# Fewer batches of attention maxima ahead of the first score, caught up two per slot, in an AdaLN block with causal attention and mixture of experts

### Which function is being tuned?

```python
x = L0_attn_x                                             # (1, 2048, 512)
sa, ca, ga, sb, cb, gb = (silu(c) @ wmod) split in six    # ga, gb floored at magnitude 0.25
h = layernorm(x) * (1 + ca) + sa
q, k, v = h @ Wqkv.T + b            # 16 heads of 32, rotary on q and k
scores = einsum("bthd,bshd->bhts", q, k * scale)
attn = softmax(scores + causal_mask)                      # over 2048 keys
x = x + ga * einsum("bhts,bshd->bthd", attn, v)
h = layernorm(x) * (1 + cb) + sb
w, sel = routing(h, gate_w)         # 32 experts of 192, top 4, and 16 small ones of 128
x = x + gb * (large(h, w, sel) + 0.05 * small(h, w, sel))
```

### What does the change do?

Four batches of maxima instead of twelve run before the first score. In the first step slots 0 to 7 then make two batches each, the second behind the slot's second pair of scores, and from slot 8 on the order is that of before. The late columns move from `s_bank` to the second half of `o_bank`: two are made while the first operands load, one behind each of the four batches, and two in slot 0. VectorE reads them after its share of slot 0, and the first product with v that writes that half waits for this. In the first step the loads of the next pair's operands, its stacks, the gate weights and the last modulation weights are issued at slots 1, 4, 1 and 7 instead of 0, 0, 1 and 1.

```diff
--- before.py
+++ after.py
@@ -416,6 +416,8 @@
 MASK = -56576.0
 KEEP_P = 8
 LEAD = 24
+LEAD_FIRST = 4
+LATE_AHEAD, LATE_LEAD = 2, 4
 TURN_LAG = 3
 
 
@@ -440,9 +442,10 @@
 ROWS_LAG = 2
 
 
-def batch_at(n):
-
-    return divmod(LEAD // 2 + n, BATCHES)
+def batches_at(n, first):
+
+    done = lambda m: min(LEAD_FIRST + 2 * m, LEAD // 2 + m) if first else LEAD // 2 + m
+    return [divmod(x, BATCHES) for x in range(done(n), done(n + 1))]
 
 
 def rows_of(ahead, b):
@@ -583,7 +586,7 @@
         m_bank = pb("m_bank", [P, 2, 2, CH])
         o_bank = pb("o_bank", [P, 2, CH])
 
-        late = s_bank[:, 1, 0:2 * KT].rearrange("p (i m) -> p i m", i=2)
+        late = o_bank[:, 1, 0:2 * KT].rearrange("p (i m) -> p i m", i=2)
         late_row = s_bank[:, 0]
         tot = s_bank[:, 1, 0:E_N]
         lg = [m_bank[:, b, 0, 0:CH // 4] for b in range(2)]
@@ -721,19 +724,20 @@
                 if st == 2:
                     blank_lists()
                 for n in range(N_S):
-                    ahead, b = batch_at(n)
-                    for to, cq in rows_of(ahead, b):
-                        if not (last and to):
-                            place_max(st + to, (s + to) % 2, cq)
-                    if (ahead, b) == (0, BATCHES - 1) and st + 2 < PAIRS:
-                        sp.wait_ge(s_max[1], (st + 1) * BATCHES)
-                        load_max_operands(st + 2, s, whole, s_ml[s])
-                    if first and n == 0:
+                    for ahead, b in batches_at(n, first):
+                        for to, cq in rows_of(ahead, b):
+                            if not (last and to):
+                                place_max(st + to, (s + to) % 2, cq)
+                        if (ahead, b) == (0, BATCHES - 1) and st + 2 < PAIRS:
+                            sp.wait_ge(s_max[1], (st + 1) * BATCHES)
+                            load_max_operands(st + 2, s, whole, s_ml[s])
+                    if first and n == 1:
                         load_max_operands(1, 1, whole, s_ml[1])
-                        load_stack(1, 1)
-                    if first and n == 1:
                         for a in range(4):
                             sp.dma_start(gate_w[:, :, a], d["gate_t"].rearrange("(k p) e -> p k e", p=P)).then_inc(s_gw, 16)
+                    if first and n == 4:
+                        load_stack(1, 1)
+                    if first and n == 7:
                         sp.dma_start(wmod_gate[:, :, :], d["wmod"].rearrange("(k p) (g n) -> g p k n", p=P, n=D)[GROUPS_2[2]]
                                      ).then_inc(s_lgate, 16)
 
@@ -741,7 +745,7 @@
             sp.wait_ge(s_ml[0], 32)
             load_stack(0, 0)
             load_max_operands(0, 0, slice(half, T), s_ml2)
-            for b in range(LEAD // 2):
+            for b in range(LEAD_FIRST):
                 for cq in rows_before_first_step(b):
                     place_max(0, 0, cq)
             for st in range(PAIRS):
@@ -1079,8 +1083,8 @@
 
 
             def late_columns():
+                dve.wait_ge(s_mod, 2)
                 for i in range(2):
-                    dve.wait_ge(s_mod, i + 1)
                     nc.vector.tensor_scalar(mod_col[:, 2 + i], late[:, i], float(i), None, ALU.add).then_inc(s_modc, 1)
 
             def gate_modulated():
@@ -1130,24 +1134,24 @@
             with nc.allow_low_precision("a count of zero"):
                 nc.vector.memset(count_h[:, :], 0.0).then_inc(s_zc, 1)
             dve.wait_ge(s_zc, 1)
-            for b in range(LEAD // 2):
+            for b in range(LEAD_FIRST):
                 for u in (2 * b, 2 * b + 1):
                     reduce_and_close(0, u)
                 for cq in rows_before_first_step(b):
                     copy_rows(0, cq, True, b)
-            late_columns()
 
             for st in range(PAIRS):
                 first, last = st == 0, st == PAIRS - 1
                 for n in slots_of(first, last):
-                    if n < N_S:
-                        ahead, b = batch_at(n)
+                    for ahead, b in batches_at(n, first) if n < N_S else ():
                         if not (last and ahead):
                             for u in (2 * b, 2 * b + 1):
                                 reduce_and_close(st + ahead, u)
                         for to, cq in rows_of(ahead, b):
                             if not (last and to):
                                 copy_rows(st + to, cq, first and not to, b)
+                    if first and n == 0:
+                        late_columns()
                     if turn_at(n, first) is not None:
                         earlier, c = turn_at(n, first)
                         normalize(st - earlier, c, first and not earlier)
@@ -1260,6 +1264,8 @@
                 else:
                     pe.wait_ge(s_exp, st * N_BLK + 4 * n + 4)
                 if kt == 0:
+                    if first and c == 1:
+                        pe.wait_ge(s_modc, 2)
                     if not (first and c < 2):
                         pe.wait_ge(s_norm, NCH * st + c - 1)
                 for j in range(2):
@@ -1336,17 +1342,17 @@
                 if n == 17:
                     ranks(1)
 
+            pe.wait_ge(s_zero, 1)
+            pe.wait_ge(s_late, 32)
+            for j in range(LATE_AHEAD):
+                late_column(j)
             pe.wait_ge(s_cst, 4)
             pe.wait_ge(s_ml[0], 32)
-            for b in range(LEAD // 2):
+            for b in range(LEAD_FIRST):
                 batch(0, 0, b, True, False)
-                if 2 <= b < 2 + 2 * KT:
-                    if b == 2:
-                        pe.wait_ge(s_late, 32)
-                    late_column(b - 2)
-            pe.wait_ge(s_zero, 1)
+                if b < LATE_LEAD:
+                    late_column(LATE_AHEAD + b)
             pe.wait_ge(s_ones, 4)
-            pe.wait_ge(s_modc, 2)
             for st in range(PAIRS):
                 s, first, last = st % 2, st == 0, st == PAIRS - 1
                 for n in slots_of(first, last):
@@ -1357,10 +1363,16 @@
                         if kt == 0:
                             pe.wait_ge(s_mrow[c], (st + 1) * 64)
                         scores(st, s, n, 0, first)
-                        batch(st, *batch_at(n), first, last)
+                        for ahead, b in batches_at(n, first)[:1]:
+                            batch(st, ahead, b, first, last)
                         if last:
                             last_step(n)
                         scores(st, s, n, 1, first)
+                        for ahead, b in batches_at(n, first)[1:]:
+                            batch(st, ahead, b, first, last)
+                        if first and n == 0:
+                            for j in range(LATE_AHEAD + LATE_LEAD, 2 * KT):
+                                late_column(j)
                     if turn_at(n, first) is not None:
                         earlier, k = turn_at(n, first)
                         turn(st - earlier, k)
```

### What does the profiler show before the change?

How to read it: one execution, slowest core, us unless ns; L and a number is a source line. 1 busy time by engine, 2 the same in 40 slices (tenths; PEclk the granted TensorE clock), 3 DMA queues, 4 the chain that set the end, 5 groups by cost and what they waited for, 6 DMA issues and landing times. The chain is left out here.

```text
span 1497.8 us, 21923 instructions
## 1 busy us (share of the span) xinstructions
PE 1377.5 (92%) x7193; PEld 838.3 (56%) x7193; DVE 960.8 (64%) x1564; ACT 652.8 (44%) x1190; POOL 501.7 (33%) x517
## 2 busy tenths in 40 slices
PE   8899988999999999999999820899999999999996
PEld 6344435434344444443444410788888888888885
DVE  2767756566666666666668781567766676667665
ACT  2232211555555555555554401455444544455443
POOL 0222130113121212111111675445545555545544
PEclk9999985999999999999999965899999999999998
DMA  9434257314242232313002330666776667766766
GB/s 291 165 99 148 77 135 151 74 43 79 52 113 59 56 66 49 75 40 82 4 1 85 117 117 8 169 166 167 196 174 165 175 169 197 193 178 180 187 169 161
DMA packets 110783, 180.96 MB, mean 121 GB/s; under 512 B 32354, under 2 KB 59490, under 8 KB 106498
## 3 DMA queue, kind: packets, MB, share of 16 engines
q1 hardware_dynamic: 89826, 136.85, 32.4%
q0 software_dynamic: 20896, 43.34, 13.8%
HBM read 131.52 MB, written 48.09 MB: 120 GB/s over the span
## 5 line engine op out<-in xcount | busy, mean ns | idle before, releaser
L913 DVE TENSOR_REDUCE max_part<-m_bank 128x2 f32<-128x1024 f32 (+2 forms) x320 | 325.9, 1061 | 214.6 <-PE m_bank L1211 151.9
L890 ACT ACTIVATE probs<-s_bank 128x512 f32<-128x512 f32 (+3 forms) x640 | 307.5, 533 | 275.8 <-PE s_bank L1252 274.9
L1268 PE MATMUL o_bank<-probs,v_all 128*33 128x512 f32 (+3 forms) x1280 | 266.2, 537 | 0.0
L1539 POOL DMA_INDIRECT out<-y_sb,rows_i x96 | 178.4, 1859 | 182.5 <-DVE y_sb L1652 161.4
L1252 PE MATMUL s_bank<-q_st,k_st 98*128 98x512 f32 (+3 forms) x640 | 229.7, 433 | 6.2 <-ACT probs L890 3.8
L1252 PEld LDWEIGHTS s_bank<-q_st,k_st 98*128 98x128 f32 x640 | 106.1, 190 | 153.4 <-issue 81.0
L1722 PE MATMUL gu<-x_p,w_gu_p 128*128 128x320 f32 x1152 | 176.6, 311 | 2.8 <-DVE x_p L1622 2.8
L1722 PEld LDWEIGHTS gu<-x_p,w_gu_p 128*128 128x128 f32 x1152 | 173.9, 190 | 7.5 <-DVE x_p L1622 3.0
L808 POOL TENSOR_SCALAR_AFFINE_SELECT probs<-probs 128x256 f32<-128x256 f32 x128 | 52.4, 409 | 292.5 <-ACT probs L890 291.2
L1517 POOL DMA_INDIRECT x_g<-x_norm,rows_g x102 | 106.2, 1041 | 102.9 <-issue 83.5
L1268 PEld LDWEIGHTS o_bank<-probs,v_all 128*33 128x33 f32 x1280 | 61.3, 110 | 117.8 <-issue 105.2
(11 more groups left out here) (186 smaller groups left out, 1805.5 us busy)
## 6 DMA issues: line engine op xcount, KB each, us to landing
w_gu<-in_w_gu SPq DMA_DIRECT2D x35, 768.0 KB, 4.8
q_st<-qk_parts SPq DMA_DIRECT2D x48, 256.0 KB, 7.9
k_st<-qk_parts SPq DMA_DIRECT2D x48, 256.0 KB, 8.7
w_d<-in_w_d SPq DMA_DIRECT2D x35, 256.0 KB, 5.4
w_d<-in_w_d SPq DMA_DIRECT2D x70, 128.0 KB, 5.7
c_gu<-in_w_gu_s SPq DMA_DIRECT2D x17, 512.0 KB, 9.0
qk_parts<-part_hi SPq DMA_DIRECT2D x32, 256.0 KB, 2.5
qk_parts<-part_lo SPq DMA_DIRECT2D x32, 256.0 KB, 2.8
```

The costliest lines, as they stand in the source:

```text
L890: nc.scalar.activation(probs[:, blk % KEEP_P, q0:], s_bank[:, h, q0:], ACT.Exp, scale=DH ** -0.5).then_inc(s_exp, 1)
L913: nc.vector.tensor_reduce(max_part[:, :, i, c], m_bank[:, u % 2, :, 0:w], AX.X, ALU.max).then_inc(s_red, 1)
L1268: last = nc.tensor.matmul(o_bank[64 * h:64 * h + DH + 1, c % 2, q0:], v_all[:, kt + j, 2 * st + h, :], probs[:, (4 * n + 2 * j + h) % KEEP ...
L1539: nc.gpsimd.indirect_dma_start(out=d["out"], out_offset=bass.IndirectOffsetOnAxis(ap=rows_i[b][0:m, j, 0:1], axis=0), in_=y_sb[b][0:m, j, ...
```

### How fast was the old version?

| | us |
|---|---|
| median of 3 runs | 1497.78 |
| lowest, highest | 1497.18, 1504.04 |
| the profiled execution's own time | 1499.56 |
| its span | 1497.8 |

### Faster or slower?

Run time went up by 0.87%.

| | us |
|---|---|
| before, median of 7 runs in the same comparison | 1497.82 (1495.24 to 1505.80) |
| after, median of 7 runs | 1514.71 (1510.20 to 1518.92) |
| ratio, with its 95% interval | 1.0087 (1.0064 to 1.0110) |
| span of the profiled execution, before and after | 1497.8 and 1513.9 |

What follows compares the result with a forecast made beforehand. TensorE was taken as the busiest engine, at its lower clock where the change acts. The 18 us earlier start, mostly paid back in slots 0 to 7, put slot 8 near 283 instead of 285.1 us: 1495 us, range 1488 to 1502.

Steps and rivals of the forecast that it cites:

- The first score: First step: it would start near 236 us instead of 253.7, with TensorE idle some 6 us before it.
- Slots 0 and 1: First step, 10.0 us before: two more batches and two late columns would make them about 17 us.
- the wait ahead of slot 2: Negated maxima of the second query chunk, made inside slot 1, would hold TensorE about 3 us; slot 2 starts near 256.
- Slots 2 to 7: First step, 21.4 us before: six more batches, 1 us each on TensorE, would make them about 27 us.
- The rival named in the prediction: Wait ahead of slot 2 and VectorE's pace keep the clock low beyond 264 us: 1502 us; no chance of its own.
- what is gained or lost by slot 8 lasts to the end: Behind slot 8 TensorE stays full, so the gain of some 2 to 3 us should last to the end.

### Why was the prediction wrong?

The forecast was 1495 us, with 1488 to 1502 as its range and 0.13 for slower by over 0.5%. The kernel took 1514.71 us against 1497.82 before, a ratio of 1.0087 (1.0064 to 1.0110).

**The main cause.** In slots 2 to 7 of the first step, each with two batches of maxima, TensorE waited again and again for VectorE's reductions, and its clock moved between its two levels instead of staying at the upper one until about 304 us; before the change it was back for good at 264 us. Those slots took 46.3 us instead of 21.4. With VectorE's reductions of the first pair cut to half their columns from the fifth batch on, all else as in the change, the waits for them from 253 to 300 us fell from 4.3 to 0.6 us, the clock was at 1.0 from 272 us, those slots took 33.0 us and the kernel 1500.51 us against 1500.11 before (ratio 0.9979 to 1.0035). So the shorter reductions gave back 13.3 us there: 3.7 us of waits, and for the rest the same work of TensorE at the upper clock instead of the lower. That waits for VectorE bring the clock down without any doubled batch was shown in the kernel before: 24 waits of about 1.3 us put into it, 31.8 us in all, lengthened it by 56.2 us (one execution of each), and the clock fell in each of the six steps that had them.

The Trainium skill, in "TensorE: Matmul & The Clock Gate", section "A second HAM failure mode: psum-queue depth-cycling", tells of a kernel where TensorE idles briefly between groups of matmuls as it cycles through the output banks, often enough that the clock oscillates. The traces here agree: 0.71, 0.66, 0.71 and 0.50 granted in the four stretches from 264 to 300 us, with waits of 0.2 to 1.5 us in them.

**Step by step.**

- The first score was forecast near 236 us, with TensorE idle for some 6 us before it. It came at 234.13, after 7.37 us of idle time. Right.
- Slots 0 and 1 were put at about 17 us and the wait ahead of slot 2 at 3 us, so that slot 2 would start near 256 us. They and the wait of 2.52 us took 19.0 us in all, and slot 2 started at 253.15. Right, and a little better than forecast.
- Slots 2 to 7 were put at 27 us: 21.4 plus six batches of 1 us each. They took 46.3. This is the step that failed. It priced the added batches at the full clock and called VectorE nearly full, but drew from that neither waits nor what they do to the clock: 13.3 of the 19.3 us that were missing went with the shorter reductions. Most of the other 6 us is the late return of the clock: even with these, slots 2 and 3 took 13.8 us instead of 7.2, mostly at the lower clock, while slots 4 to 7, at the upper one, took 4.9 us more than before for their four added batches, close to the 1 us each of the forecast. The waits come about so: the second batch comes one pair of scores (0.73 us at the full clock) behind the first and needs the two halves of `m_bank` that VectorE takes 2.36 us to reduce, so it waits even where VectorE has time left in the slot. With that distance opened, by making the second batch between the halves of the product with v, the waits fell from 4.3 to 1.1 us in all; those left come where VectorE is nearly full indeed, busy for 7.16 of the 8 us from 272 to 280 and for 7.42 of the next 10.
- The rival named in the prediction was the one that happened: the wait ahead of slot 2 and VectorE's pace keep the clock low beyond 264 us. Its time, 1502 us, was 12.7 us short, and it put two causes together of which VectorE's pace is the larger. With six batches ahead instead of four, nothing waits ahead of slot 2 and the hole before the first score is 3.50 us instead of 7.37, yet the kernel took 1509.82 us, ratio 1.0053 (1.0031 to 1.0075), with the clock as low from 264 to 290 us; and with both holes left and the reductions halved nothing was lost.
- That what is gained or lost by slot 8 lasts to the end was right: 14.4 us behind at slot 8, 14.4 at the start of the experts, 16.1 at the end.

**Why even without the waits nothing was gained.** With half reductions slot 8 started at 286.10 us, against 285.09 before the change. The 10.5 us of the earlier slot 2 went into slots 2 to 7, which took 11.6 us more than before: six more batches, and a clock that was back only near 267 us, not earlier than the 264 us of before, although the scores began 18 us sooner. Of the eight batches moved, those of slots 0 to 3 still ran at the lower clock, and only the four of slots 4 to 7 at the upper one; and the time before the first score that they had filled was now an idle stretch of 7.7 us.

**What stays open.** How short or rare the waits must be to be harmless, and whether they alone decide. With the second batch moved between the halves of the product with v, the waits for the maxima from 253 to 300 us were 1.1 us in all, the clock rose at 270 us, and it still fell at 285; that kernel took 1513.27 us, ratio 1.0084 (1.0052 to 1.0115), so most of the loss stayed with a quarter of the waits. The same kernel can also go either way: with six batches ahead two of ten executions took 1501.70 and 1503.15 us and the others 1509.19 to 1511.63, and with half reductions two of ten took 1509.22 and 1512.50 us and the others 1496.43 to 1501.50. In a kernel with twelve batches ahead, four slots without a batch and four with two in each step, and half reductions in the latter, waits of 0.35 to 0.46 us for ScalarE in four slots running were not followed by a fall in the first step. VectorE's load was changed together with the waits in the half reductions; the run with waits alone speaks against the load as what lowers the clock, and no run had the load without the waits. Moving the late columns to the output bank was not tried alone.

### What carries over to other kernels?

Before work is bunched in front of a consumer with two buffers, compare the time between two productions with the time that the consumer needs for one, not only the consumer's busy share over the stretch. Price a short wait of TensorE that comes back in every iteration by what it does to the granted clock as well: here the loss that went with 3.7 us of waits was 13.3 us. Leaving work out of a stretch gives nothing back where another engine then sets the pace: where TensorE had to wait for ScalarE's exponentials, four slots without their batches took 14.2 us, with them 14.3. And a start that comes earlier is worth only what is no longer idle or no longer at the lower clock; an idle stretch that was filled before and isn't any more is on the bill.

### What did the runs show of the hardware that was not expected?

- With waits of 1.3 us put into the kernel before, one in each of four slots that began 4 to 6 us apart, the granted clock fell from 1.0 to the lower level (1.2 GHz) behind the third of them: 0.66 in the stretch from 340 to 350 us. It fell in all six steps that had them.
- In the kernel with four empty slots and then four with two batches each, the clock fell about 10 us behind the start of the first doubled slot and was 0.50 from 294 to 304 us, with TensorE shown busy all the time. A busy share of 10.00 of 10 us is therefore no sign of a high clock.
- In the change's own trace the clock rose for stretches of a few us (scores of 0.74 us at 267.75) and fell again (1.22 us at 299.47), several times in 40 us.
